# Attention loop of a two-layer kernel: keys placed by DMA, value steps in pairs, PSUM banks divided anew

**Profiler page.** How to read it: one execution, slowest core, us unless ns; L and a number is a source line. 1 busy time by engine, 2 the same in 40 slices (tenths; PEclk the granted TensorE clock), 3 DMA queues, 4 the chain that set the end, 5 groups by cost and what they waited for, 6 DMA issues and landing times.

```text
span 1242.7 us, 25307 instructions
## 1 busy us (share of the span) xinstructions
PE 1045.0 (84%) x6717; PEld 739.9 (60%) x6718; DVE 740.6 (60%) x1659; ACT 770.0 (62%) x1787; POOL 507.3 (41%) x922
## 2 busy tenths in 40 slices
PE   4648889999999999999997899999925683799990
PEld 3524445555555555555543788888823463799990
DVE  7757567666676776666763544434458891455545
ACT  3425767788787877887875455555536450566653
POOL 2038773333323323332324033333331477366663
PEclk9879999999999999999998999999976797899995
DMA  9941110000000000000012311111161111455526
GB/s 200 174 61 43 36 39 4 2 0 0 0 0 0 0 0 0 0 0 0 1 34 103 99 48 44 43 47 43 32 190 36 54 52 52 125 141 140 141 75 203
DMA packets 77048, 70.18 MB, mean 56 GB/s; under 512 B 8428, under 2 KB 63480, under 8 KB 76982
## 3 DMA queue, kind: packets, MB, share of 16 engines
q1 hardware_dynamic: 67462, 52.09, 17.8%
q0 software_dynamic: 8864, 16.94, 4.1%
q10 hardware_dynamic: 656, 0.34, 0.1%
HBM read 40.40 MB, written 30.31 MB: 57 GB/s over the span
## 4 chain that ended last, share of the span: by engine, by line
PE 66%; POOL 11%; ACT 6%; DMA 5%; issue 5%; DVE 4%; SPq 2%; ACTq 0%; POOLq 0%
PE psum L1473 11%; PE psum L1454 10%; PE psum L1414 10%; POOL sorted_rows L1596 8%; PE psum L1358 6%; PE psum L1315 5%; PE psum L1230 3%; PE psum L1437 3%; DMA bias_rows<-bias_p 3%; PE psum L1232 3%; PE psum L1231 3%; ACT pT L1139 2%; PE psum L1304 2%; ACT kz L1107 2%; PE psum L1417 2%
## 5 line engine op out<-in xcount | busy, mean ns | idle before, releaser
L810 DVE TENSOR_REDUCE mpart<-psum 128x4 f32<-128x512 f32 x576 | 364.0, 686 | 181.7 <-PE psum L1417 104.2
L1139 ACT ACTIVATE pT<-psum 128x512 f32<-128x512 f32 (+3 forms) x768 | 338.5, 500 | 132.4 <-PE psum L1473 125.2
L1473 PE MATMUL psum<-qm,kz 128*128 128x512 f32 (+2 forms) x768 | 289.5, 406 | 9.6 <-ACT pT L1139 8.6
L1680 POOL TENSOR_SCALAR_AFFINE_SELECT pT<-pT 128x128 f32<-128x128 f32 x512 | 150.3, 304 | 338.8 <-ACT pT L1139 333.3
L1414 PE MATMUL psum<-kz,qs 128*128 128x512 f32 x576 | 236.3, 425 | 20.0 <-ACT qs L1110 17.3
L1473 PEld LDWEIGHTS psum<-qm,kz 128*128 128x128 f32 x768 | 140.4, 191 | 75.9 <-ACT pT L1139 58.2
L1454 PE MATMUL psum<-pT,Vs 128*32 128x512 f32 (+3 forms) x1536 | 164.5, 500 | 16.6 <-POOL pT L1680 16.5
L1414 PEld LDWEIGHTS psum<-kz,qs 128*128 128x128 f32 x576 | 107.8, 189 | 116.7 <-DVE mpart L810 80.3
L1596 POOL DMA_INDIRECT sorted_rows<-rows,slot_i x128 | 126.2, 986 | 81.8 <-issue 36.2
L1618 POOL DMA_INDIRECT expert_rows<-yo,destf x71 | 68.9, 970 | 159.4 <-ACT yo L1012 154.2
L1628 POOL DMA_INDIRECT expert_rows<-pyo,destf x78 | 92.8, 1189 | 62.3 <-DVE pyo L734 47.7
(11 more groups left out here) (218 smaller groups left out, 1774.1 us busy)
## 6 DMA issues: line engine op xcount, KB each, us to landing
praw<-in_w SPq DMA_DIRECT2D x39, 256.0 KB
yback<-expert_rows SPq DMA_DIRECT2D x16, 512.0 KB, 7.4
sorted_rows<-pad_rows SPq DMA_DIRECT2D x1, 5070.0 KB, 59.2
px<-sorted_rows SPq DMA_DIRECT2D x39, 130.0 KB, 3.1
sorted_rows<-pad_rows SPq DMA_DIRECT2D x1, 4615.0 KB, 29.9
xg<-sorted_rows SPq DMA_DIRECT2D x71, 65.0 KB, 1.8
wst<-in_W SPq DMA_DIRECT2D x4, 1024.0 KB, 6.6
xres<-in_x SPq DMA_DIRECT2D x4, 512.0 KB, 8.5
```

The costliest lines, as they stand in the source:

```text
L810: nc.vector.reduce_max(mpart[:, :, i, jt], psum[:, bank, :].rearrange("p (j k) -> p j k", j=HPG), AX).then_inc(sem("ring_vec"), 1)
L1139: nc.scalar.activation(pT[:, (g % 4) * HPG + j, 0:width], psum[:, bank, skip:skip + width], ACT.Exp, scale=HD ** -0.5).then_inc(sem("exp_d ...
L1473: nc.tensor.matmul(psum[:, 4 + (NB * n + u) % SCORES, 0:width + skip], kz[n % 2][:, j, jt * P:(jt + 1) * P], qm[n % 2][:, q0 - skip:q0 + w ...
L1680: nc.gpsimd.affine_select(out=blk, in_=blk, compare_op=ALU.is_ge, fill=0.0, base=0, pattern=[[1, P]], channel_multiplier=-1).then_inc(sem( ...
```

**Old kernel.**

| what | value |
|---|---|
| median of 3 runs | 1244.93 us (1244.46 to 1246.55) |
| profiled execution, its own time | 1244.88 us |
| its span in the trace | 1242.7 us |
| TensorE matmul busy, whole span | 1045.0 us (84%) |
| VectorE, ScalarE, GpSimd busy, whole span | 740.6, 770.0, 507.3 us |
| in 200 to 560 us, inside the attention loop: TensorE, VectorE, ScalarE, GpSimd busy | 355.8, 250.5, 288.3, 117.1 of 360 us |
| granted TensorE clock there | 1.00 |
| from one burst of key copies on the chain to the next (335.06 to 370.61 us), one iteration | 35.6 us |

**Task.**

```python
xn = layernorm(x)
q, k, v = (split_heads(lora_linear(xn, w, a, b)) for w, a, b in (q, k, v weights))
scores = einsum('bhqd,bhkd->bhqk', q, k) / sqrt(8)
scores = where(tril, scores, -inf)
attn = softmax(scores)                       # exact, causal
ctx = einsum('bhqk,bhkd->bhqd', attn, v)
x = x + lora_linear(ctx, wo, ao, bo) + moe(xn)      # 8 experts, top 2
xn = layernorm(x)
x = x + min_gru(xn) + moe(xn)                       # 8 experts, top 2
```

**Patch.** The key transposes of both halves now belong to iteration n+2 and sit at u = 34 and u = 40 (before: n+2 at 34, n+1 at 6). ScalarE copies each half once, unmasked, to a staging buffer kst, and the sync engine's DMA queue copies the four heads' rows into their partitions of kz, 32 partitions by 2 KB each, once the scores that read the old keys are done; TensorE waits for the DMA where it waited for ScalarE. Only iterations n < 0 write kz by masked copies. Value steps are issued two at a time, at every second group of four score blocks, and the last two of an iteration at u = 3 of the next. The ring has three banks and the score blocks four. A turn of the loop holds six iterations, with the same five iterations outside it.

```diff
--- before.py
+++ after.py
@@ -149,6 +149,7 @@
 
 
         kz = [at(f"kz{i}", Z + 16384 * i, [HPG, SEQ], F32R) for i in range(2)]
+        kst = [at(f"kst{i}", Z + 159744 + 2048 * i, [CHUNK], F32R) for i in range(2)]
         QK = at("QK", Z + 32768, [2, NIT, TPB * HPG, HD])
         Vn = at("Vn", Z + 65536, [NIT, TPB, HPG * HD])
         qs = [at(f"qs{i}", Z + 81920 + 4096 * i, [SEQ], F32R) for i in range(2)]
@@ -268,7 +269,7 @@
 
 
 
-        RING, SCORES, OUT = 4, 3, 7
+        RING, SCORES, OUT = 3, 4, 7
         GROUPED = [(0, jt) for jt in range(TPB // 2)] + [(1, jt) for jt in range(TPB)]
         NGROUPED = len(GROUPED)
         NB = HPG * NGROUPED
@@ -293,9 +294,7 @@
                 while nxt and given < len(a) and (given + 1) * sum(cost_b) <= len(a) * sum(cost_b[:u + 1]):
                     units.append((u, a[given]))
                     given += 1
-                if u == 6 and nxt:
-                    units.append((u, ("k", 1)))
-                if u == 7 and n >= 1:
+                if u == 10 and n >= 1:
                     units.append((u, ("o", 1)))
                 if u == 27 and n >= 0:
                     units.append((u, ("o", 0)))
@@ -303,13 +302,15 @@
                     units.append((u, ("k", 0)))
                 if u in (36, 38) and nxt2:
                     units.append((u, ("q", (u - 36) // 2)))
-                if u in (41, 44) and nxt:
+                if u == 40 and nxt2:
+                    units.append((u, ("k", 1)))
+                if u in (42, 44) and nxt:
                     units.append((u, ("m", int(u == 44))))
             return units
 
         by_vector = ("A", "o")
 
-        FRONT = [(0, ("k", 0)), (0, ("q", 0)), (0, ("q", 1))]
+        FRONT = [(0, ("k", 0)), (0, ("k", 1)), (0, ("q", 0)), (0, ("q", 1))]
         BACK = [(0, ("o", 1))]
 
         def ring_before(n):
@@ -347,7 +348,7 @@
         PER_VEC = sum(1 for _, w in STEADY if w[0] in by_vector)
         PER_SCA = PER_ALL - PER_VEC
 
-        assert 2 * PER_ALL % RING == 0 and NB % SCORES == 0 and NGROUPED % 4 == 0
+        assert 6 * PER_ALL % RING == 0 and NB % SCORES == 0 and NGROUPED % 4 == 0
         assert len(ring_units(1)) == PER_ALL and len(ring_units(NIT - 3)) == PER_ALL
 
         def upto(n, name):
@@ -372,9 +373,9 @@
 
             for n in (-1, 0, 1):
                 body(n, None)
-            with eng.Fori(0, NIT - 5, 2) as turn:
-                body(2, turn)
-                body(3, turn)
+            with eng.Fori(0, NIT - 9, 6) as turn:
+                for n in range(2, 8):
+                    body(n, turn)
             for n in (NIT - 2, NIT - 1):
                 body(n, None)
 
@@ -483,6 +484,23 @@
             sp.wait_ge(sem("bias_rows_out"), 16)
             sp.dma_start(bz[0:3, :], bias_rows).then_inc(sem("bz_in"), 16)
 
+            def key_stacks(n, turn):
+
+                if n < 0 or n + 2 >= NIT:
+                    return
+                for half in range(2):
+                    wait(sp, "ring_sca", upto(n, ("k", half)), PER_SCA, turn)
+                    if turn is not None:
+                        sp.sem_inc(sem("sync_waited"), 1)
+                    wait(sp, "b_full", NB * n + (32 if half == 0 else NB), NB, turn)
+                    if turn is not None:
+                        sp.sem_inc(sem("sync_waited"), 1)
+                    for j in range(HPG):
+                        r = slice(32 * j, 32 * j + 32)
+                        sp.dma_start(kz[n % 2][r, j, half * CHUNK:(half + 1) * CHUNK].bitcast(F32),
+                                     kst[half][r, :].bitcast(F32)).then_inc(sem(f"kz_in{half}"), 16)
+
+            attention_iterations(sp, key_stacks)
             sp.wait_ge(sem("ring_full"), all_upto(NIT - 2, ("m", 1)))
             for n in range(4):
                 src = (W1, W3)[n // 2].rearrange("e d f -> d e f")[:, 4 * (n % 2):4 * (n % 2) + 4, :]
@@ -1098,14 +1116,14 @@
                 wait(a, "ring_full", idx, PER_ALL, turn)
                 kind, half = w[0], w[1]
                 r = slice(half * CHUNK, (half + 1) * CHUNK)
-                if kind == "k":
-                    m = n + 2 if half == 0 else n + 1
-
-                    if m >= 2:
-                        wait(a, "b_full", NB * (m - 2) + (32 if half == 0 else NB), NB, turn)
+                if kind == "k" and n < 0:
                     for j in range(HPG):
-                        last = nc.scalar.activation(kz[m % 2][:, j, r], psum[:, bank, :], ACT.Copy,
+                        last = nc.scalar.activation(kz[n % 2][:, j, r], psum[:, bank, :], ACT.Copy,
                                                     scale=cst[:, C_HEAD + j:C_HEAD + j + 1])
+                elif kind == "k":
+                    if n >= 1:
+                        wait(a, f"kz_in{half}", 64 * n, 64, turn)
+                    last = nc.scalar.copy(kst[half][:], psum[:, bank, :])
                 elif kind == "q":
                     last = nc.scalar.copy(qs[n % 2][:, r], psum[:, bank, :])
                 else:
@@ -1135,12 +1153,12 @@
 
                             wait(a, "pv_done", NGROUPED * n + g - 3, NGROUPED, turn)
                         _, width, skip = b_columns(g)
-                        bank = 4 + (NB * n + u) % SCORES
+                        bank = RING + (NB * n + u) % SCORES
                         nc.scalar.activation(pT[:, (g % 4) * HPG + j, 0:width], psum[:, bank, skip:skip + width],
                                              ACT.Exp, scale=HD ** -0.5).then_inc(sem("exp_done"), 1)
-                    if u == 3 and n >= 1:
+                    if u == 6 and n >= 1:
                         take_outputs(n - 1, turn, 1)
-                    if u == 20 and n >= 0:
+                    if u == 22 and n >= 0:
                         take_outputs(n, turn, 0)
                     if u == 12 and n + 2 < NIT:
 
@@ -1407,10 +1425,12 @@
                     m = n + 1
 
                     if (i, jt) == (0, 0):
-                        count = upto(m - 2, ("q", 1)) if m - 2 >= -1 else len(FRONT)
+                        count = upto(m - 2, ("k", 1)) if m - 2 >= -1 else len(FRONT)
                         wait(pe, "ring_sca", count, PER_SCA, turn)
-                    if (i, jt) == (TPB // 2, TPB // 2):
-                        wait(pe, "ring_sca", upto(n, ("k", 1)), PER_SCA, turn)
+                        if m >= 2:
+                            wait(pe, "kz_in0", 64 * (m - 1), 64, turn)
+                    if (i, jt) == (TPB // 2, TPB // 2) and m >= 2:
+                        wait(pe, "kz_in1", 64 * (m - 1), 64, turn)
                     last = nc.tensor.matmul(psum[:, bank, :], qs[m % 2][:, i * P:(i + 1) * P],
                                             kz[m % 2][:, :, jt * P:(jt + 1) * P], start=True, stop=(i != jt))
                     if i == jt:
@@ -1423,9 +1443,8 @@
                     wait(pe, "o_taken", 2 * n + 1 - half, 2, turn)
                     src = oT[:]
                 elif w[0] == "k":
-                    m = n + 2 if half == 0 else n + 1
-                    wait(pe, "tok_ready", m + 1, 1, turn)
-                    src = tk[m % 2][:].rearrange("p x r -> p (x r)")
+                    wait(pe, "tok_ready", n + 3, 1, turn)
+                    src = tk[n % 2][:].rearrange("p x r -> p (x r)")
                 elif w[0] == "q":
                     wait(pe, "tok_ready", n + 3, 1, turn)
                     src = tq[n % 2][:].rearrange("p x r -> p (x r)")
@@ -1470,13 +1489,15 @@
                             wait(pe, "exp_done", NB * n + u + 1 - SCORES, NB, turn)
                         jt = GROUPED[g][1]
                         q0, width, skip = b_columns(g)
-                        nc.tensor.matmul(psum[:, 4 + (NB * n + u) % SCORES, 0:width + skip],
+                        nc.tensor.matmul(psum[:, RING + (NB * n + u) % SCORES, 0:width + skip],
                                          kz[n % 2][:, j, jt * P:(jt + 1) * P],
                                          qm[n % 2][:, q0 - skip:q0 + width],
                                          start=True, stop=True).then_inc(sem("b_full"), 1)
-                    if u == 1 and n >= 1:
+                    if u == 3 and n >= 1:
+                        pv(n - 1, turn, NGROUPED - 2)
                         pv(n - 1, turn, NGROUPED - 1)
-                    if n >= 0 and u % HPG == HPG - 1 and u > HPG:
+                    if n >= 0 and u % (2 * HPG) == HPG - 1 and u > HPG:
+                        pv(n, turn, u // HPG - 2)
                         pv(n, turn, u // HPG - 1)
                     for w in fills.get(u, ()):
                         ring_fill_signal(n, turn, w, cn)
@@ -1490,6 +1511,7 @@
             for _, w in FRONT:
                 ring_fill_signal(-2, None, w, cf)
             attention_iterations(pe, body)
+            pv(NIT - 1, None, NGROUPED - 2)
             pv(NIT - 1, None, NGROUPED - 1)
             ce = Count(NIT, None)
             for _, w in BACK:
```

**After the run.** The edit cost 0.79% of the run time.

The changed kernel took 1254.88 us (median of 6 runs, 1253.61 to 1258.65) against 1245.01 us before: ratio 1.0079, 95% interval 1.0061 to 1.0097. It is slower by some 10 us, where 35 us less was forecast. The profiled execution has a span of 1253.2 us, 10.5 us over that of before.

A forecast was written before the change was run, and what follows sets the result against it. The prediction took TensorE as nearly the whole bound of the attention loop. Its terms, 1.2 + 2.2 - 0.4 - 0.5 = 2.5 us an iteration, gave 35 us in 14 iterations: 1,210 us, range 1,190 to 1,236.

The forecast's parts named there:

- TensorE is nearly the whole bound: Attention loop: TensorE issues scores, ring blocks and value steps in one order, so whatever holds it is paid in full.
- Pairing saves 1.2 us an iteration: Value steps: pairing removes six of twelve entries and exits an iteration, about 0.2 us each, saving 1.2 us.
- Three ring banks let VectorE run dry at each pair; 0.5 us: Ring: three blocks cover 1.87 us, a pair lasts 2 x 0.99; TensorE may wait for a bank, costing 0.5 us an iteration.
- four score banks cover a pair for ScalarE: Score blocks: four banks cover a pair of value steps for ScalarE; no cost booked.
- Keys by DMA give 2.2 us an iteration, less 0.4: Key stack: eight masked copies become two plain ones, saving 2.2 us an iteration; 0.4 taken back for the two copies.
- The DMAs landed in 2.0 us, in time: Key DMAs: on an idle queue, estimated to land before the next iteration's ring needs them, half an iteration later.
- The way in which it could end slower: Ring blocks: VectorE holds TensorE at most, over 0.1 us at each of 36, 3.6 us an iteration, near 1,260 us; slower 0.08.

**Why the prediction was wrong.**

The forecast was 1,210 us, 35 us faster; measured were 1254.88 us, 10 us slower. The main cause: no iteration got shorter. What the DMA placement of keys saved (0.9 us an iteration, measured alone) was spent by issuing value steps in pairs (0.74 us) and by leaving the ring three PSUM banks (0.67 us), so that an iteration of the loop went from 35.6 to 36.07 us instead of down by 2.5. On top came 5.5 us once, where the loop of six iterations jumps back, and a loop that starts 5.2 us later. The last stretch of attention gave 6.4 us back.

- **TensorE is nearly the whole bound, so what is taken from it is gained.** This was the step that failed first. TensorE read as 355.8 of 360 us busy, but the ends of matmuls are modelled. Followed through VectorE, an iteration is 29.3 us from the first to the last of its 36 ring blocks (0.62 us each, and the gaps in which VectorE has no block), 5.0 us for the maxima, their two transposes and ScalarE's two copies, and 1.3 us to the next iteration's first block. Time saved on TensorE counted only where it shortened a gap of VectorE or that end. The change with its pairs taken out shows it: pairs give TensorE less to do, yet an iteration took 0.74 us more with them, 0.6 between VectorE's first and last block and 0.2 at the end.

- **Pairing saves 1.2 us an iteration.** Wrong in sign. It cost 0.74 us with the change's own banks (35.33 to 36.07 us). With four ring and three score banks and keys by DMA it cost 1.2 (34.66 to 35.88), but there TensorE also stood 1.2 us for ScalarE's exponentials, which it did not without pairs. With pairs alone in the kernel before it was 2.6 (35.6 to 38.16; the kernel took 1272.57 us against 1235.4), but there TensorE stood 3.3 us an iteration for ScalarE's exponentials against 0.4 before, 2.21 of it behind the masked key copies, which the change no longer has. Each includes the later output copies that pairs need; what these cost alone was not measured. The saving on TensorE is real: a pair takes 1.85 us, two single steps 2 x 0.99. But a longer block of work on an engine that feeds another in order is a longer gap for the other: VectorE stood idle for 1.32 and 2.14 us behind two pairs, 3.5 us together, and without pairs for 0.56, 0.55 and 1.28 us, 2.4 together, behind the three single steps in the same part of the iteration. A pair also lies between the two transposes of the maxima, which start 2.54 us apart, against 1.92 before and 1.66 in the change without pairs.

- **Three ring banks let VectorE run dry at each pair; 0.5 us.** The mechanism was right, the size was not far off, but it was booked as a small loss beside a gain from the pairs. With single steps three ring banks cost 0.67 us an iteration. With pairs, giving the ring its fourth bank back gained only 0.19 us: VectorE's two gaps shrank to 0.84 and 1.54 us, but the bank came from the scores, and TensorE then stood 0.7 us for exponentials in places where the change has no such stop. That four score banks cover a pair for ScalarE, as the prediction said, held.

- **Keys by DMA give 2.2 us an iteration, less 0.4.** Right in kind, half in size. Alone it took an iteration from 35.6 to 34.66 us, 0.9 us. The 2.2 us were a share of the chain of waits (6.1% of 80 us); TensorE itself had stood only 0.4 us an iteration for ScalarE's exponentials (4.2 us in ten). When the copies left, VectorE's gaps behind value steps, 0.83 and 0.99 us, stayed as they were. The DMAs landed in 2.0 us, in time, as estimated. That kernel as a whole was still slower than before, 1245.3 against 1236.4 us: its loop starts later, and at each jump ScalarE stalls.

- **The turn of six iterations was given no price.** Nothing in the sum stood for it. In the kernel before, with that alone changed, the iteration at the jump took 40.15 us against 35.5, and the kernel 1.0023 times as long (1.0008 to 1.0039). The trace shows why: in 250 to 610 us the kernel before loads no instructions at all, the changed one 60 packets, and at the jump TensorE is idle for 2.95 us, then runs 5.5 us at 0.50 of its clock, with matmuls 0.43 us apart. The Trainium skill, "Runtime: NRT & Kernel Launch", section "Instruction fetch mechanics", says that a taken branch to a target outside the instructions held forces a fetch before execution goes on. For six iterations a turn the trace agrees: with no key DMA in the kernel, 58 packets were loaded in 250 to 600 us and TensorE stood 3.04 us at the jump.

- **The start of the loop was given no price either.** Both halves of the first keys now precede the first ring block, and the masked copies of the next keys' second half stand between the queries and the maxima. Iteration 0's preparation ended 5.2 us later (104.55 to 109.78): the first block came 2.7 us later, the blocks took 1.5 and the end 1.0 us longer. The size varies between runs: of the kernels tried later, two with the old order ended that preparation at 93.3 and 94.4 us, four with the new order at 97.6 to 100.4.

- **The way in which it could end slower** named VectorE holding TensorE at most ring blocks, 3.6 us an iteration and 1,260 us. That wait is in the trace, 0.60 us between blocks instead of 0.47; the cost was a fraction of it, 0.67 us an iteration with single steps. That 1254.88 us lies near 1,260 is luck: the jump (5.5 us) and the later start (5.2 us), which it did not name, come to as much as the whole 10 us.

What the 6.4 us at the end are is not isolated. In the last iteration there are no ring blocks; GpSimd's diagonal masks run there beside VectorE's splitting of weights. In the kernel before TensorE stood 4.95 us for such masks, and the granted clock was 0.50 for 10.2 us of the stretch; after the change it stood 2.35 us, with 3.4 us at 0.50. The stretch took 35.0 us before, 28.6 after, 29.3 in the change without pairs, and 33.9 to 34.7 in all other runs.

**What to carry to other kernels.**

Before a saving on a busy engine is booked, follow one period of the loop through the engine that consumes its work as well, block by block, with the gaps and the return path: a modelled busy share near 99% (355.8 of 360 us) was no bound here. Joining pieces of work on a producer lengthens the consumer's gaps unless buffers cover the joined piece, and it must not land on the path by which the next period starts. It also leaves the place empty where a piece ran beside another engine's burst. A longer loop body can have a price at the jump that no row of the kernel before shows (4.6 us here); look for instruction packets inside the loop and price one jump.

**What of the hardware was not expected.**

- Keys by DMA alone, with two iterations a turn, made ScalarE load instructions again at each jump: 24 packets in 250 to 600 us and 4.23 us of idle time at one jump, 3.0 to 4.3 us an iteration there. ScalarE has 343 instructions a turn in the trace of that kernel and 355 in that of the kernel before, which loads none. Length alone does not explain it; where the code lies might, but that was not tried.
- Three microseconds of idle TensorE were followed by 5.5 us at the 1.2 GHz level, so that a jump cost more than its wait.
- A GpSimd mask that takes 0.29 us in the loop took 1.3 us beside VectorE's casts of weights (2.44 us for two) and 2.34 us beside its subtractions (4.67 us for two), about as long as the VectorE instruction itself; once these had ended, masks took 0.29 us again.
- In the kernel before with pairs alone, TensorE stood 2.21 us in every iteration; in every second or third the granted clock fell 1.5 us later to 0.50, the 1.2 GHz level, for some 3 us, and the iteration took 39.8 us instead of 38.16.
